# A two-layer graph network on one core: the means shared between two engines, x in a second layout by columns, and x loaded after the edge windows

### What is the reference?

```python
def _sage_conv(h, src, dst, deg_inv, W_self, W_neigh, b):
    h_neigh = segment_sum(h[src], dst, N) * deg_inv[:, None]
    return h @ W_self + h_neigh @ W_neigh + b

def _L0_gnn_ref(x, src, dst, ...):
    h = relu(_sage_conv(x, src, dst, deg_inv, W_self1, W_neigh1, b1))   # 128 -> 150
    return _sage_conv(h, src, dst, deg_inv, W_self2, W_neigh2, b2)      # 150 -> 128

x = _layernorm(x + _L0_gnn_ref(x, src, dst, ...))
x = _layernorm(x + _L1_gnn_ref(x, edge_index, edge_type_3, edge_weight, ...))
```

### What does the change do?

- SP issues its nine windows before x, and x in two DMAs by partitions, 0 to 111 and 112 to 124, in place of one of 125 partitions.
- In the front stage ACT works on the windows before it makes the high part of x. The checks of x are split: the positive sign early, the negative one after the prefix copies.
- The comparison with the next edge goes from GpSimd (a subtract) to DVE (a not-equal). The low part of x is no longer a subtract of GpSimd: PE forms it in PSUM, seven groups of four tiles, as identity times x plus minus identity times the high part, and ACT copies each group out times 2048. This stands before the sort loop on PE. GpSimd's edge rows are made after the numbers are ready, and the flag waits for neither.
- In the build loop ACT copies out the low sums and later scales the joined sums by the inverse degree into the mean, and copies the inverse degree. DVE keeps the maximum, one add and the reciprocal.
- x comes a second time from the host, laid out by columns. In the first convolution its transposed tiles are loaded by DMA, five ahead, into the place that the copy from PSUM filled. The inner layer has a buffer of its own.

```diff
             sp.dma_start(sampled_i, dst_samples.rearrange("(p c) -> p c", p=P)).then_inc(DST_IN, 16)
-            sp.dma_start(x_sb[:], x.rearrange("(t p) f -> p t f", p=P)).then_inc(X_IN, 16)
             window_loads(sp, 0, 0, WINDOW_SHARES[0])
+            x_rows = x.rearrange("(t p) f -> p t f", p=P)
+            for first, end in ((0, SPREAD), (SPREAD, P)):
+                sp.dma_start(x_sb[first:end], x_rows[first:end]).then_inc(X_IN, 16)
             sp.wait_ge(consts, 1)
...
+                def load_columns(t):
+                    sp.dma_start(cols1[:, t % SLOTS, 0:P], x_columns[:, t * P:(t + 1) * P]).then_inc(XT_IN[t % SLOTS], 16)
+
+                sp.wait_ge(slots_saved, 16)
+                sp.wait_ge(hots_ready[0], 2)
+                for t in range(SLOTS):
+                    load_columns(t)
...
+                for t in range(SLOTS, TILES):
+                    sp.wait_ge(h_ready, t - SLOTS + 1)
+                    load_columns(t)
...
             window_loads(pool, 2, WINDOW_SHARES[1], TILES)
+            nc.gpsimd.memset(buckets, 0.0).then_inc(buckets_cleared, 1)
+            iota(place_iota, [[1, PLACES], [0, 2]], base=1).then_inc(ident_made, 1)
             windows_landed(pool)
-            nc.gpsimd.tensor_tensor(next_step, win_next, win_dst, ALU.subtract).then_inc(next_compared, 1)
-            pool.wait_ge(high_ready, 1)
-            nc.gpsimd.tensor_tensor(x_low.rearrange("p (t f) -> p t f", f=F), x_sb[:], xhl[:, :, 0:F],
-                                    ALU.subtract).then_inc(low_made, 1)
+            pool.wait_ge(numbers_ready, 1)
             nc.gpsimd.tensor_scalar(tripled, win_src, R, None, ALU.mult).then_inc(tripled_made, 1)
             pool.wait_ge(tripled_made, 1)
             nc.gpsimd.tensor_tensor(rel_row, tripled, win_typ, ALU.add).then_inc(rows_made, 1)
-            nc.gpsimd.memset(buckets, 0.0).then_inc(buckets_cleared, 1)
-            iota(place_iota, [[1, PLACES], [0, 2]], base=1).then_inc(ident_made, 1)
 
             pool.wait_ge(flag_ready, 1)
...
             window_loads(act, 1, WINDOW_SHARES[0], WINDOW_SHARES[1])
-            act.wait_ge(X_IN, 16)
-            act.wait_ge(consts, 1)
-            nc.scalar.activation(xhl[:, :, 0:F], x_sb[:], ACT.Copy).then_inc(high_ready, 1)
             windows_landed(act)
             nc.scalar.activation(src_1, win_src, ACT.Copy, bias=2.0 * P + 1.0).then_inc(src_shifted, 1)
             nc.scalar.activation(half_w, win_w, ACT.Copy, bias=0.5, scale=0.5).then_inc(weights_halved, 1)
 
+            act.wait_ge(X_IN, 32)
+            act.wait_ge(consts, 1)
+            nc.scalar.activation(xhl[:, :, 0:F], x_sb[:], ACT.Copy).then_inc(high_ready, 1)
             checked = [0]
...
-            sum_outside(x_sb[:].rearrange("p t f -> p (t f)"), 0)
-            act.wait_ge(W_IN, 16 * 9)
-            sum_outside(w1s[:], 1)
-            sum_outside(w1n[:], 1)
+            x_flat = x_sb[:].rearrange("p t f -> p (t f)")
+            sum_outside(x_flat, 0, signs=(1.0,))
...
+                if h == 0:
+                    act.wait_ge(W_IN, 16 * 9)
+                    sum_outside(w1s[:], 1)
+                    sum_outside(w1n[:], 1)
+            sum_outside(x_flat, 0, signs=(-1.0,))
...
-                act.wait_ge(low_made, 1)
-                nc.scalar.activation(xhl[:, :, F:2 * F], x_low.rearrange("p (t f) -> p t f", f=F), ACT.Copy,
-                                     scale=LOW).then_inc(pairs_ready, 1)
+                for c, (first, end) in enumerate(LOW_PARTS):
+                    act.wait_ge(low_built, c + 1)
+                    nc.scalar.activation(
+                        xhl[:, first:end, F:2 * F],
+                        bank(5 + c % 2, 0, (end - first) * F)[0:P, :].rearrange("p (t f) -> p t f", f=F),
+                        ACT.Copy, scale=LOW).then_inc(low_kept, 1)
+                act.wait_ge(low_kept, len(LOW_PARTS))
+                act.sem_inc(pairs_ready, 1)
...
+                def keep_low(t, u):
+
+                    act.wait_ge(sums_ready, t + 1)
+                    nc.scalar.activation(low[:, u, :], bank(6 + u, F, 2 * F)[0:P, :], ACT.Copy, scale=1.0 / LOW).then_inc(low_part, 1)
+
+                def keep_mean(t, u, fresh=False):
+
+                    act.wait_ge(degree_step, t * 2 + 2)
+                    act.wait_ge(sums_read, t + 1)
+                    copy(deg_inv[:, one(t)], rstd[:, u:u + 1])
+                    if not fresh:
+                        act.wait_ge(mean_stored[u], (t - u) * 8)
+                    nc.scalar.activation(mean_out[:, u, :], low[:, u, :], ACT.Copy,
+                                         scale=rstd[:, u:u + 1]).then_inc(mean_ready, 1)
+
+                keep_tile(0)
+                keep_tile(1)
+                for t in (2, 3):
+                    keep_low(t - 2, t % 2)
+                    keep_tile(t)
+                    keep_mean(t - 2, t % 2, fresh=True)
+                with act.Fori(2, TILES // 2) as i:
+                    for u in range(2):
+                        keep_low(i * 2 + (u - 2), u)
+                        keep_tile(i * 2 + u)
+                        keep_mean(i * 2 + (u - 2), u)
+                keep_low(TILES - 3, 0)
+                keep_tile(TILES - 1)
+                keep_mean(TILES - 3, 0)
+                for t in range(TILES - 2, TILES):
+                    keep_low(t, t % 2)
+                    keep_mean(t, t % 2)
...
                         t, k, _ = back(1)
                         act.wait_ge(g_ready, t + 1)
                         act.wait_ge(turned, t + 1)
-                        copy(cols1[:, k, :].rearrange("p (a n) -> p a n", a=2)[:, :, 0:P],
-                             conv_bank(k, 0, 256).rearrange("p (a n) -> p a n", a=2)[:, :, 0:P]).then_inc(cols_ready, 1)
+                        copy(cols1[:, k, 128:128 + P], conv_bank(k, 128, 128 + P)).then_inc(cols_ready, 1)
                     if has(2):
                         t, k, _ = back(2)
                         act.wait_ge(h_ready, t + 1)
-                        nc.scalar.activation(cols1[:, k, 0:P], conv_bank(k, 256, 256 + P), ACT.Relu, bias=b1a[:])
-                        nc.scalar.activation(cols1[:, k, 128:128 + P], conv_bank(k, 384, 384 + P), ACT.Relu,
+                        nc.scalar.activation(hidden[:, k, 0:P], conv_bank(k, 256, 256 + P), ACT.Relu, bias=b1a[:])
+                        nc.scalar.activation(hidden[:, k, 128:128 + P], conv_bank(k, 384, 384 + P), ACT.Relu,
                                              bias=b1b[:]).then_inc(relu_done, 1)
                     if has(3):
...
             V.tensor_tensor(dst_1, win_dst, tile_1, ALU.add)
+            V.tensor_tensor(next_differs, win_next, win_dst, ALU.not_equal)
             step(V.tensor_scalar(src_hi, src_hi, 2.0 - ROUND, None, ALU.add))
-            dve.wait_ge(next_compared, 1)
-            step(V.scalar_tensor_tensor(out=is_self, in0=next_step, scalar=0.0, in1=is_self, op0=ALU.not_equal, op1=ALU.mult))
+            step(V.tensor_tensor(is_self, is_self, next_differs, ALU.mult))
...
             dve.wait_ge(numbers_ready, 1)
-            dve.wait_ge(low_made, 1)
-            dve.wait_ge(rows_made, 1)
             dve.wait_ge(flag_parts, 1)
...
                 def mean(t, u, fresh=False):
 
                     sums = lambda a, b: bank(6 + u, a, b)[0:P, :]
-                    dve.wait_ge(sums_ready, t + 1)
+                    dve.wait_ge(low_part, t + 1)
+                    if not fresh:
+                        dve.wait_ge(mean_ready, t - 1)
                     V.tensor_scalar(rstd[:, u:u + 1], sums(2 * F, 2 * F + 1), 1.0, None, ALU.max).then_inc(degree_step, 1)
+                    V.tensor_tensor(low[:, u, :], sums(0, F), low[:, u, :], ALU.add).then_inc(sums_read, 1)
                     dve.wait_ge(degree_step, t * 2 + 1)
                     V.reciprocal(rstd[:, u:u + 1], rstd[:, u:u + 1]).then_inc(degree_step, 1)
-                    dve.wait_ge(degree_step, t * 2 + 2)
-                    V.tensor_copy(deg_inv[:, one(t)], rstd[:, u:u + 1])
-                    V.tensor_scalar(low[:, u, :], sums(F, 2 * F), rstd[:, u:u + 1], 1.0 / LOW, ALU.mult, ALU.mult).then_inc(conv_step, 1)
-                    dve.wait_ge(conv_step, t + 1)
-                    if not fresh:
-                        dve.wait_ge(mean_stored[u], (t - u) * 8)
-                    V.scalar_tensor_tensor(out=mean_out[:, u, :], in0=sums(0, F), scalar=rstd[:, u:u + 1], in1=low[:, u, :],
-                                           op0=ALU.mult, op1=ALU.add).then_inc(mean_ready, 1)
 
                 def both_hots(t):
...
+                pe.wait_ge(high_ready, 1)
+                for c, (first, end) in enumerate(LOW_PARTS):
+                    if c > 1:
+                        pe.wait_ge(low_kept, c - 1)
+                    low_bank = bank(5 + c % 2, 0, (end - first) * F)[0:P, :]
+                    mm(low_bank, ident[0:P, 0:P], x_sb[:, first:end, :].rearrange("p t f -> p (t f)"), start=True, stop=False)
```

(44 more changed lines are left out.)

### What does the profiler show before the change?

How to read it: one execution, slowest core, us unless ns; L and a number is a source line. 1 busy time by engine, 2 the same in 40 slices (tenths; PEclk the granted TensorE clock), 3 DMA queues, 4 the chain that set the end, 5 groups by cost and what they waited for, 6 DMA issues and landing times.

```text
span 710.6 us, 18063 instructions
## 1 busy us (share of the span) xinstructions
PE 593.2 (83%) x5764; PEld 547.4 (77%) x5764; DVE 542.2 (76%) x1161; ACT 377.3 (53%) x1270; POOL 254.3 (36%) x265
## 2 busy tenths in 40 slices
PE   0035666799889899999999899999999999999995
PEld 0024555788888899989999688998889888988895
DVE  1498999899999935556799389787978797878762
ACT  0616221565656646623333776675567556655762
POOL 5440000000000000000000278777777777777771
PEclk9998555699999999999999999999999999999999
DMA  4200000100000020002311211222221222122121
GB/s 114 63 0 21 19 0 0 42 13 15 13 15 15 13 93 21 1 2 64 138 55 55 65 48 42 60 51 59 55 55 48 59 55 52 51 59 56 50 59 33
DMA packets 25994, 30.72 MB, mean 43 GB/s; under 512 B 7041, under 2 KB 21618, under 8 KB 25945
## 3 DMA queue, kind: packets, MB, share of 16 engines
q0 software_dynamic: 7136, 14.49, 7.9%
q1 hardware_dynamic: 17513, 15.17, 6.9%
q10 hardware_dynamic: 1296, 0.42, 0.3%
HBM read 20.70 MB, written 9.36 MB: 42 GB/s over the span
## 4 chain that ended last, share of the span: by engine, by line
POOL 31%; PE 25%; issue 21%; DVE 16%; SPq 2%; DMA 2%; DVEq 1%; ACT 0%; POOLq 0%; PEldq 0%; ACTq 0%
POOL big L675 31%; PE ps L1662 10%; PE ps L1549 4%; DVE pairs L1095 4%; PE ps L1673 2%; DVE big L1067 2%; SPq L481 2%; DVE big L1020 2%; PE ps L1647 1%; PE ps L1648 1%; PE ps L1612 1%; DVE big L1000 1%; DVE big L987 1%; DVE slots L1126 1%; PE ps L1638 1%
## 5 line engine op out<-in xcount | busy, mean ns | idle before, releaser
L768 ACT ACTIVATE big<-ps 125x125 f32<-125x125 f32 (+3 forms) x864 | 266.0, 374 | 103.9 <-PE ps L1576 44.5
L675 POOL DMA_INDIRECT big<-y_table,big x216 | 227.1, 1052 | 125.3 <-issue 125.3
L1718 PE MATMUL ps<-big,x_sb 125*128 125x125 f32 x650 | 125.3, 274 | 0.0
L612 POOL IOTA big<- 128x256 f16 (+4 forms) x6 | 4.7, 802 | 299.3 <-PE ps L1662 298.9
L1718 PEld LDWEIGHTS ps<-big,x_sb 125*128 125x128 f32 x650 | 97.5, 190 | 3.6
L1716 PE MATMUL ps<-big 125*128 125x250 f16 x338 | 91.5, 271 | 6.2 <-ACT big L768 6.2
L1702 PE MATMUL ps<-big 128*128 128x250 f16 x338 | 93.5, 280 | 0.6 <-ACT features L768 0.6
L1095 DVE TENSOR_TENSOR pairs<-slots 128x3584 bf16<-128x3584 f16 (+1 forms) x50 | 92.2, 1886 | 1.6 <-issue 1.5
L1717 PE MATMUL ps<-big 125*128 125x250 f16 x338 | 90.7, 268 | 0.0
L1662 PEld LDWEIGHTS ps<-pairs,big 125*125 (+1 forms) x625 | 69.4, 136 | 8.6 <-issue 3.9
L1612 PE MATMUL ps<-features,big 125*125 125x257 f16 x625 | 74.8, 275 | 0.0
(11 more groups left out here) (193 smaller groups left out, 990.7 us busy)
## 6 DMA issues: line engine op xcount, KB each, us to landing
y_table<-features SPq DMA_DIRECT2D x25, 187.5 KB
big<-y_table,big POOLq DMA_INDIRECT x216
x_sb<-in_x SPq DMA_DIRECT2D x1, 1562.5 KB
means_dram<-slots SPq DMA_DIRECT2D x25, 62.5 KB
out<-big SPq DMA_DIRECT2D x12, 125.0 KB
pairs<-means_dram SPq DMA_DIRECT2D x1, 687.5 KB
slots_dram<-slots SPq DMA_DIRECT2D x1, 650.0 KB, 3.2
big<-slots_dram SPq DMA_DIRECT2D x1, 650.0 KB, 4.1
```

Of the source, the lines that this page charges most:

```text
L675: pool.indirect_dma_start(out=feat_t[:, u, j * F:(j + 1) * F], out_offset=None, in_=y_table, in_offset=bass.IndirectOffsetOnAxis(ap=idx_t[ ...
L768: copy = lambda o, a: nc.scalar.activation(o, a, ACT.Copy)
L1718: mm(ps[:, FULL:FULL + P], x1_self[:, u, :] if first else x_sb[:, b - 1, :], a1[:, at, :], start=first, stop=last).then_inc(block_used, 1)
```

### How fast was the old version?

| | us |
|---|---|
| time, median of 3 (lowest to highest) | 711.22 (710.95 to 711.9) |
| the profiled execution's own time | 712.25 |
| its span in the profile | 710.6 |
| PE busy | 593.2 (83%) |
| DVE busy | 542.2 (76%) |
| ACT busy | 377.3 (53%) |
| POOL busy | 254.3 (36%) |

### What was predicted before the run?

Loads and DVE were taken to set the pace up to the sort loop, and DVE in the build loop, with PE as the floor. 711.2 - 13.5 + 4 - 15.5 + 4.5 - 2.7 gave 688 us, range 679 to 698.

### Faster or slower?

The kernel now needs 2.7% less time.

The changed kernel takes 691.48 us (median of four, 690.26 to 692.65) against 711.09 us: ratio 0.9725, 95% interval 0.9704 to 0.9747, so 19.6 us less. The spans of the two profiles are 710.6 and 689.9 us.

| point in the program | before, us | after, us | shift | step |
|---|---|---|---|---|
| DVE's first operation on the windows | 27.74 | 19.61 | -8.1 | -8.1 |
| DVE marks the edges | 43.34 | 27.39 | -15.9 | -7.8 |
| flag written | 68.14 | 52.63 | -15.5 | +0.4 |
| first one-hot rows of the build loop | 125.33 | 113.13 | -12.2 | +3.3 |
| PE begins the last 50 matmuls of sums | 248.61 | 222.61 | -26.0 | -13.8 |

The account below looks back on a forecast made before the run.

Parts of the forecast that it names:

- The windows would end 8.5 us earlier behind nothing: Front: with x loaded behind them, SP's nine windows should end near 17.8 instead of 26.3 us, 8.5 us earlier.
- GpSimd's subtract drew out a DVE operation, 7 us with its neighbours: Front, up to the marks: without GpSimd's subtract of x, DVE's 6.24 us operation and its neighbours save about 7 us.
- The flag gives back 2 us: Front: the negative check of x and the weight checks stand later on ACT; the flag gives back about 2 us.
- The low parts on PE cost the sort loop 4 us: Before the sort loop: PE's seven groups take 7.5 to 15 us, DVE's four slots hide about 8, 4 are lost.
- The build loop gains 15.5 us: Build loop: DVE's mean shrinks from 1.27 to about 0.55 us; 0.65 us saved on each of 24 tiles, 15.5 us.
- The last mean's wait moves from DVE to ACT and gives back 4.5 us: Ahead of the first convolution: ACT instead of DVE waits for the store behind the means' load, giving back 4.5 us.
- Then dropping 25 transposes brings 2.7 us: First convolution: PE drops 25 transposes of 0.11 us, saving 2.7 us.
- the falling clock only as a way to a slower end: Sort stalled 10 us, convolution and build loop longer at half clock: 30 us more, 718 us; chance of slower 0.03.

### Why was the prediction right, and where it missed?

The forecast was 688 us, 679 to 698, and 691.5 was measured. The measured gain of 19.6 us has one main cause in each of two stages. The front became 15.5 us shorter up to the flag, because the edge windows no longer stood in SP's queue behind x (issued in 10.06 instead of 18.07 us) and because DVE no longer worked beside GpSimd's subtract (one operation took 0.39 instead of 6.24 us). The loop that builds the count matrix became 13.8 us shorter in the profile, because with part of the mean's work moved to ACT it no longer ran at DVE's pace but at PE's (4.28 instead of 4.96 us a tile). Three other places gave back 8.6 us: the sort loop, a wait on a DMA ahead of the first convolution, and half clock behind that wait. With x loaded first again, in one DMA, the changed kernel took 697.9 us, 7.2 more by the ratios; with GpSimd's subtract of x cut to one tile the kernel before took 704.6 instead of 710.3 us; with ACT's share in the means alone it took 702.1.

- *The windows would end 8.5 us earlier behind nothing.* Right: SP's nine windows took 10.06 us to issue instead of 18.07, and DVE began 8.1 us earlier. Not foreseen was why x did not then become the limit. Split into 112 and 13 partitions, and with some of the weights beside it, the core's DMAs moved 210 to 290 GB/s in the main part, where 125 partitions in one DMA moved at 108; with the order kept and the split undone the kernel took 695.4 us, 4.4 more, since DVE then waited 4.36 us for ACT, whose work had been held up by x. The Trainium skill's page "DMA: Bandwidth & Descriptors", section "Why a DMA increments its semaphore by 16 and not by 1", says that a copy uses the largest number of engines up to 16 that divides the slowest dimension of both its sides, which makes 5 for 125 partitions and 16 for 112. The traces agree: a DMA share of 0.3 against 0.9 or more.
- *GpSimd's subtract drew out a DVE operation, 7 us with its neighbours.* Right: from the first operation to the marks DVE took 7.8 us less. The operation of 6.24 us took 0.39 in the changed kernel and 0.64 with the subtract alone cut short. The Trainium skill's page "GPSIMD Engine Reference", section "Specifications", has the SBUF interfaces shared with VectorE, with contention against operations that read two SBUF inputs or run in a two-port mode. The traces agree for two inputs: beside a GpSimd subtract the two-input comparison took 1.86 us instead of 0.96. The operation that took 6.24 instead of 0.39 us has one input, and no row here shows in which mode it ran.
- *The flag gives back 2 us.* Too large: it gave back 0.4. ACT's last check did end 2.5 us later, counted from the marks, but the kernel before had slack there: ACT waited 1.33 us for DVE before its next step, and DVE had other work while ACT did that step. With both used up, DVE waited only 0.32 us for ACT. In the profile after, the chain that ended last runs through ACT from 35.8 us almost up to the flag; in the one before it ran through DVE.
- *The low parts on PE cost the sort loop 4 us.* 3.3 measured; DVE's wait is 2.85 of them. PE needed 9.1 us, between the 7.5 at full and the 15 at half clock, since the clock rose in the middle (0.75 on the mean).
- *The build loop gains 15.5 us.* The mechanism held: DVE's mean shrank from about 1.27 to 0.53 us, and PE is the limit now, busy 85.0 of 85 us, with 4.28 us a tile where the prediction had 4.2 us of bare work. What was mis-sized is the number of tiles: the prediction counted 24 at 0.65 us, but the saving of 0.68 us comes on 21, from the third tile's sums on, which is 14.3 us. Ahead of them the loop runs partly at half clock and gained nothing: the granted clock rose 11.7 us after the loop's first one-hot rows in the profile before and 12.8 us after, and that took 0.5 us of the 14.3. Where the clock rose after 9.4 to 10.7 us, in five other runs with this loop, the loop took 107.9 to 108.5 us instead of 109.5. Up to 1.6 us of this term is therefore the moment of the clock in one execution and not the change.
- *The last mean's wait moves from DVE to ACT and gives back 4.5 us.* Right: 4.7. ACT waited 3.73 us for a store that SP had issued behind 0.9 MB of loads in the same queue. With the store put ahead of the loads the wait was gone.
- *Then dropping 25 transposes brings 2.7 us.* This is the step that failed: the stretch became 0.6 us longer instead. The transposes were worth 2.1 us, shown by the run in which both waits were gone (49.1 us for the stretch against 51.2 in the kernel before and 51.8 in the changed one). But PE had stood 5.2 us behind ACT's wait, its granted clock was 0.52 for the next 5 us, and the sixth tile waited 0.51 us for its columns. The prediction had the falling clock only as a way to a slower end and not in the sum. This miss of 3.3 us is the largest. With 2.0 us too little gain put in the front, 0.7 too much loss in the sort loop, 1.7 too much gain in the build loop and 0.2 in ACT's wait, the steps come to 2.5 us over the forecast; the last 1 us is between the profiles, which differ by 20.7 us, and the timed medians, which differ by 19.6.

The two waits of SP's queue hide each other. With the store alone put ahead of the loads the kernel took 692.9 us, no gain, since PE then waited 7.12 us for columns behind the next load; from the last sums to the second convolution it was even 3.5 us slower than the changed kernel. With the columns on GpSimd's queue as well it took 684.1, that stretch was 5.5 us faster, and the clock stayed at 1.00 in it.

### What carries over to other kernels?

When work moves from one engine to another, its waits move too: ask what stands next in the program of the engine that takes them over, and count the clock that PE loses while it waits. A wait on a DMA can be the queue's order and not the transfer. Undoing one such wait can bring nothing while a second one stands behind it, so look for both before judging the first. And compare two runs stage by stage before a difference of 1 or 2 us is put down to an edit: the total can hold the clock of a stage that the edit does not touch.

### What did the runs show of the hardware that was not expected?

- Undisturbed, one DMA of 125 partitions moved 108 GB/s on three tenths of the DMA engines; while x moved as 112 and 13 partitions, with some of the weights, it was 210 to 290 GB/s at a share of 0.9 or more.
- A DVE operation of 0.39 us stretched to 6.24 us beside a GpSimd subtract of 6.78 us and ended 0.3 us after it, as if DVE had waited for nearly all of it and not shared with it.
- TensorE's granted clock fell to the 1.2 GHz level while PE stood 5.2 us in the changed kernel, and 7.1 us with the store ahead; with a stand of 1.8 us and one of 0.4 us, at the same place in the program, it stayed at 2.4 GHz.
- Near the start of the build loop the granted clock rose at moments between 9.4 and 12.8 us after the first one-hot rows, though PE had been busy 2.38 or 2.39 of the 3 us up to the ninth in all eight profiles. With the rise at 12.8 instead of 9.5 us the loop was 1.6 us longer.
